# Output tiles of six chunks stored plainly, expert additions in halves, one entry gather, state copies on another engine

### What does this kernel compute?

```python
xn = layernorm(x)
# state-space block
u, v = split(xn @ in_proj_w.T + in_proj_b)
delta = softplus(u @ delta_proj_w.T)
B = u @ b_proj_w.T + b_proj_b                  # 8 groups x 16 states
uc = silu(causal_conv4(u))
h[t] = exp(delta[t] * A) * h[t-1] + delta[t] * uc[t] * B[t]   # scan over 2,048 tokens
y[t] = sum_n h[t, n] * c[n];  attn = y * silu(v)
# feed-forward block
shared = swiglu(xn @ w_shared_in) @ w_shared_out
w = top-2 weights of softmax(xn @ w_gate + gate_bias)
hid = swiglu(xn @ w1_shared)
routed = sum_e w[:, e] * (hid @ w2[e])
out = x + attn + shared + routed
```

### What was edited?

- Output tiles of chunks 0 to 5 are stored plainly from the SyncE queue. x of such a chunk is then added in one 2 MB transfer, HBM to HBM, that GpSimd issues after the eight stores of the chunk have landed. Chunks 6 and 7 keep the copy of x ahead and the adds.
- The adds (of the last two chunks and of the experts) go in halves of 512 columns, each half with a counter of its own. The output is seen as twice as many half rows for the expert adds.
- The 71 reads of entries and the casts of token numbers become one gather of 71 rows of 128 entries, two transposes on TensorE (`lt`) and four VectorE operations (`tk`).
- The 192 copies of the scan's last column into `state` move from GpSimd to ScalarE, at the same slots.
- Setup: the gate of chunk 0 comes earlier, the zero fills and the copies of x are issued later, and the weight conversions in HBM get `max_dma_last_dim=2048`.

```diff
         elif kind == "ou":
             free = on_act(a, ("ou",) + args)
-            on_pool(a + 1, ("add",) + args)
+            if c >= CADD:
+                on_pool(a + 1, ("add",) + args)
+            else:
+                sp.append((a + 1, ("ost",) + args))
+                if args[1:] == (1, 3):
+                    on_pool(a + 8, ("xacc", c))
...
-            if args[1] == 1:
-                on_pool(a + 1, ("eadd", c))
+            on_pool(a + 1, ("eadd",) + args)
...
-            on_pool(4 * i + 5, ("stt", i))
+            on_act(4 * i + 5, ("stt", i))
...
-        on_pool(t0 - 6, ("ent", e))
-        on_pool(t0 - 1, ("tk", e))
         on_pool(t0, ("gth", e))
...
+    on_pool(t0 + ES + 1, ("ent", 0))
...
-    for c in range(NCH):
-        sp.append((128 * c - 100 if c else -60, ("xcp", c)))
+    for c in range(CADD, NCH):
+        sp.append((128 * c - 200, ("xcp", c)))
+    sp.append((100, ("init",)))
...
+                    elif kind == "ost":
+                        c, hh, i = key[1:]
+                        n = 8 * c + 4 * hh + i
+                        s.wait_ge(S.ac_ou, n + 1)
+                        t0 = TC * c + 128 * i
+                        s.dma_start(out_h[t0:t0 + 128, TC * hh:TC * (hh + 1)], ost[:, n % 2, :]
+                                    ).then_inc(oss[n % 2], 16)
...
                             if n >= 2:
-                                sc.wait_ge(S.s_add, 16 * (ADD_POS[("add",) + ou_key(n - 2)] + 1))
+                                nm, val = ost_done(n - 2)
+                                sc.wait_ge(SEM[nm], val)
                             sc.activation(ost[:, n % 2, :], bank(key), AF.Copy).then_inc(S.ac_ou, 1)
+                        elif kind == "stt":
+                            sc.wait_ge(S.s_scan, 4 * c + 4)
+                            r0 = 4 * c % R_H
+                            m0 = 4 * (c % 32)
+                            sc.activation(state[:, m0:m0 + 4], h[:, r0:r0 + 4, TC - 1], AF.Copy
+                                          ).then_inc(S.ac_stt, 1)
...
+                        elif kind == "xacc":
+                            g.wait_ge(S.os0, 64 * (c + 1))
+                            g.wait_ge(S.os1, 64 * (c + 1))
+                            if c > 0:
+                                g.wait_ge(S.s_xa, 16 * c)
+                            g.dma_start(out_h[TC * c:TC * (c + 1), :], x_h[TC * c:TC * (c + 1), :],
+                                        accum_op=ALU.add, max_dma_last_dim=2048).then_inc(S.s_xa, 16)
...
-                            g.indirect_dma_start(ent[:, c % 8, :], None, lst_h[:, :], off(eidx[:, c:c + 1])
-                                                 ).then_inc(ens[c % 8], 16)
+                            g.indirect_dma_start(ent[0:NB, :], None,
+                                                 lst_h.rearrange("(a b) f -> a (b f)", b=128),
+                                                 off(ridx[0:NB, 0:1])).then_inc(S.s_ent, 16)
...
-                            g.wait_ge(S.ac_em, 2 * c + 2)
-                            g.wait_ge(S.s_xcp, 16 * NCH)
-                            g.wait_ge(S.s_add, 16 * ADD_POS[key])
-                            g.indirect_dma_start(out_h[:, :], off(toki[:, c % 8:c % 8 + 1]),
-                                                 eout[:, c % 2, :], None, compute_op=ALU.add
-                                                 ).then_inc(S.s_add, 16)
+                            hh = key[2]
+                            g.wait_ge(S.ac_em, 2 * c + hh + 1)
...
+                            g.wait_ge(ads[hh], 16 * ADD_POS[key])
+                            g.indirect_dma_start(out_h.rearrange("t (a f) -> (t a) f", a=2),
+                                                 off(toki[:, hh, c:c + 1]),
+                                                 eout[:, c % 2, TC * hh:TC * (hh + 1)], None, compute_op=ALU.add
+                                                 ).then_inc(ads[hh], 16)
```

More of the change, by code:

```diff
@@ L33 @@
 NB = NTOK * 2 // 128 + E - 1
-ES = 14
-LROWS = E * NTOK + 1024
+ES = 16
+LROWS = E * NTOK // 128 + 8
+CADD = 6
 STAGE7 = 128 * 7
@@ L64, in wanted_items @@
         w.append((b + 62, "bp", (c,)))
-        w.append((b + 17, "gt", (c,)))
-        w.append((b + 38, "rk", (c,)))
+        w.append((b + 17 if c else -65.5, "gt", (c,)))
+        w.append((b + 38 if c else -52, "rk", (c,)))
     room = [q for q in range(78, STAGE7 - 10) if not 74 <= q % 128 < 94]
@@ L82, in wanted_items @@
         w.append((t + 5.0, "em", (e, 1)))
+    w.append((STAGE7 - 12, "lt", (0,)))
     w.sort(key=lambda x: x[0])
@@ L206, in build_plan @@
             free = on_act(a, ("ou",) + args)
-            on_pool(a + 1, ("add",) + args)
+            if c >= CADD:
[4 more added lines that the diff above has]
+                    on_pool(a + 8, ("xacc", c))
+        elif kind == "lt":
+            for n in range(4):
+                free = on_dve(a + n, ("tk", n))
         elif kind == "xe":
@@ L348, in bank_done @@
         return "ac_ou", 8 * a[0] + 4 * a[1] + a[2] + 1
+    if kind == "lt":
+        return "dv_tk", 4
     if kind == "xe":
@@ L374, in piece_done, with ost_done @@
     return "pe_ou", 8 * a[0] + 4 * a[1] + a[2] + 1
-ADD_POS = {key: n for n, key in enumerate(k for _, k in POOL_L if k[0] in ("add", "eadd"))}
+ADD_POS = {}
+for _h in range(2):
+    _seq = [k for _, k in POOL_L if k[0] in ("add", "eadd") and k[2] == _h]
+    ADD_POS.update((key, n) for n, key in enumerate(_seq))
+    N_ADD = len(_seq)
 STT_POS = [0] * (NSCAN // 4)
-for _n, _i in enumerate(k[1] for _, k in POOL_L if k[0] == "stt"):
+for _n, _i in enumerate(k[1] for _, k in ACT_L if k[0] == "stt"):
     STT_POS[_i] = _n + 1
-def ou_key(n):
-    return n // 8, n // 4 % 2, n % 4
+def ost_done(n):
+    c, hh, i = n // 8, n // 4 % 2, n % 4
+    if c < CADD:
+        return ("os0", "os1")[n % 2], 16 * (n // 2 + 1)
+    return ("s_ad0", "s_ad1")[hh], 16 * (ADD_POS[("add", c, hh, i)] + 1)
 G_POS = {}
@@ L397 @@
 NPER = 66
-T_LT, T_IB, T_IB2, T_KC, T_P, T_E0 = 0, 64, 64 + NB, 64 + 2 * NB, 96 + 2 * NB, 97 + 2 * NB
-NTAB = 105 + 2 * NB
+T_LT, T_IB, T_KC, T_P, T_E0 = 0, 64, 64 + NB, 96 + NB, 97 + NB
+NTAB = 105 + NB
 def pack_inputs(inp):
@@ L475, in pack_inputs @@
     out["ktab"] = kt
-    lst = np.zeros((LROWS, 2), f)
-    lst[:, 1] = NTOK + np.arange(LROWS) % 128
+    lst = np.zeros((LROWS, 128, 2), f)
+    lst[:, :, 1] = NTOK + p[None, :]
     out["lst0"] = lst
@@ L503, in build @@
     hid_h = dint("hid", [NTOK + 128, 512], F32)
-    lst_h = dint("lst", [LROWS, 2], F32)
+    lst_h = dint("lst", [LROWS * 128, 2], F32)
     sem_names = """
-    sx0 sx1 s_ks s_kp s_kt s_wu0 s_wu1 s_wd0 s_wd1 s_wbp s_wgt s_w10 s_w11 s_w12 s_w13 s_ws0 s_ws1 s_ws2 s_ws3 s_w2c s_xcp s_pad
-    pc0 pc1 pc2 pc3 pc4 pc5 rp0 rp1 rp2 rp3 rp4 rp5 rp6 rp7 br0 br1 s_bst s_dst0 s_dst1 us0 us1
-    sc0 sc1 hs0 hs1 en0 en1 en2 en3 en4 en5 en6 en7 gt0 gt1 wl0 wl1 s_add
+    sx0 sx1 s_ks s_kp s_kt s_wu0 s_wu1 s_wd0 s_wd1 s_wbp s_wgt s_w10 s_w11 s_w12 s_w13 s_ws0 s_ws1 s_ws2 s_ws3 s_w2c s_xcp s_pad s_lst
+    pc0 pc1 pc2 pc3 pc4 pc5 rp0 rp1 rp2 rp3 rp4 rp5 rp6 rp7 br0 br1 s_bst os0 os1 s_xa s_dst0 s_dst1 us0 us1
+    sc0 sc1 hs0 hs1 s_ent gt0 gt1 wl0 wl1 s_ad0 s_ad1
     s_scan s_exp s_dbu
[L511 to L514, removed]
+    pe_y pe_xt pe_u pe_bp pe_gt pe_rk pe_dl pe_cv pe_v pe_si pe_hd pe_ou pe_lt pe_xe pe_em
+    ac_set ac_xn ac_xt ac_u ac_bp ac_ge ac_de ac_dl ac_ct ac_vt ac_st ac_ht ac_stt ac_ou ac_xe ac_em
+    dv_set dv_bn dv_g dv_cv dv_v dv_z dv_s dv_m dv_hs dv_hm dv_et dv_tk
+    po_set po_lx po_ln po_halo po_du
     """.split()
@@ L573, in build @@
         pidx = T("pidx", [128, 2, 2, 4], U32)
[L574 to L577, removed]
+        ridx = T("ridx", [128, 1], U32)
+        old = win[:, 0].rearrange("p k m -> p (k m)")
+        toki = old.bitcast(U32)[:, 0:3 * NB].rearrange("p (a b) -> p a b", a=3)
+        widx = old.bitcast(U32)[:, 3 * NB:4 * NB]
+        wrow = old.bitcast(F32)[:, 4 * NB:5 * NB]
         kset = z[:].rearrange("p a b -> p (a b)")[:, 0:NSET]
@@ L583, in build @@
         etmp2 = xn[:].rearrange("p a b -> p (a b)").bitcast(F32)[:, 0:8 * NB]
-        ecol = xtok[:, 0, NTAB:NTAB + 24 + 5 * NB]
+        ecol = xtok[:, 0, NTAB:NTAB + 48 + 3 * NB]
+        ent = xtok[:, 0, 640:896]
         rows = [hrow[:, 0, :], hrow[:, 1, :]]
@@ L614, in _ @@
                 s.dma_start(xtok[:, 1, :], x_h[128:256, :]).then_inc(S.sx1, 16)
+                s.dma_start(kper[:], kper_h).then_inc(S.s_kp, 16)
                 s.dma_start(kset, kset_h).then_inc(S.s_ks, 16)
[L616 to L620, removed]
+                s.dma_start(lst_h.rearrange("(a b) f -> a (b f)", b=128),
+                            lst0_h.rearrange("a b f -> a (b f)")).then_inc(S.s_lst, 16)
                 for slot, key in SP_L:
@@ L676, in _ @@
                                     ).then_inc(uss[n % 2], 16)
+                    elif kind == "init":
```

(86 more changed lines are left out.)

40 lines of the change are left out of this document (15 added, 25 removed).

### Where does the old version spend its time?

One profiled execution on the slowest core, in us unless ns is written; L12 is line 12 of the kernel. 1 busy time (PEld: TensorE's weight loads), 2 busy tenths in 40 slices (PEclk: granted clock), 3 DMA queues, 4 the chain that ended last, 5 costly groups with the idle time before them and its releaser, 6 DMA issues.

```text
span 2595.3 us, 36621 instructions; the slowest of 8 cores (2557.7 to 2595.3 us)
## 1 busy us (share of the span) xinstructions
PE 1713.8 (66%) x8408; PEld 727.8 (28%) x8408; DVE 1577.1 (61%) x1781; ACT 1207.8 (47%) x1852; POOL 1770.8 (68%) x1886
## 2 busy tenths in 40 slices
PE   2405767686668576777976776788677566666665
PEld 1102323232224132323332332333233223222222
DVE  2007959885979498888979979899876530000000
ACT  2205655454645454565665547556555332222222
POOL 4007868675868586787877768787888765556554
PEclk9756979897889778988998988899888778888788
DMA  9995575978588766647565663754576656767775
GB/s 179 113 126 177 128 125 141 182 128 138 154 182 129 128 161 180 100 118 186 124 122 152 164 98 110 175 116 116 158 206 149 142 129 125 162 139 159 158 161 94
DMA packets 156193, 371.90 MB, mean 143 GB/s; under 512 B 28656, under 2 KB 46192, under 8 KB 152368
## 3 DMA queue, kind: packets, MB, share of 16 engines
q1 hardware_dynamic: 112000, 229.36, 35.9%
q0 software_dynamic: 43984, 140.20, 31.3%
HBM read 438.35 MB, written 123.28 MB: 216 GB/s over the span
## 4 chain that ended last, share of the span: by engine, by line
DMA 36%; issue 20%; DVE 17%; POOL 12%; another core or an unknown queue 6%; ACT 4%; PE 2%; SPq 1%; DVEq 1%; POOLq 0%; ACTq 0%
DMA out<-xtok,toki 15%; DMA out<-ost 12%; DVE h L873 11%; POOL dbu L1144 9%; DMA ring<-wsb 2%; DMA xtok<-x 2%; ACT pA L731 2%; DMA rep<-dud 1%; DMA dud<-du 1%; DVE du L1055 1%; DMA brep<-bd 1%; DVE smid L1088 1%; DVE hrow L1106 1%; DMA ent<-lst,eidx 1%
## 5 line engine op out<-in xcount | busy, mean ns | idle before, releaser
L1144 POOL TENSOR_TENSOR dbu<-rep,brep 128x512 bf16<-128x512 bf16 x1024 | 1193.7, 1249 | 146.3 <-DVE h L873 127.3
L873 DVE TENSOR_TENSOR_SCAN h<-pA,state,dbu 128x512 bf16<-128x512 f32 x768 | 947.8, 1267 | 221.3 <-POOL dbu L1144 149.5
L731 ACT ACTIVATE pA<-rep,acol 128x512 f32<-128x512 bf16 x1024 | 704.2, 691 | 677.2 <-DVE h L873 661.3
L1291 PE MATMUL pG<-xnT,ring 128*128 128x512 bf16 x1536 | 393.8, 406 | 87.8 <-DMA ring<-wsb 42.1
L1411 PE MATMUL pG<-w1s,xn 128*128 128x512 bf16 x1136 | 337.2, 462 | 117.2 <-DMA w1s<-w2b,widx 96.5
L873 DVE TENSOR_TENSOR_SCAN h<-pA,dbu 128x512 bf16<-128x512 f32 x256 | 300.1, 1205 | 48.4 <-POOL dbu L1144 26.8
L1284 PE MATMUL pY<-h,csel 128*32 128x512 bf16 x1024 | 111.0, 422 | 261.8 <-DVE h L873 255.6
L1378 PE MATMUL pG<-w1s,xnT 128*128 128x512 bf16 x1024 | 267.3, 409 | 20.2 <-DVE v_s L1062 8.1
L836 ACT ACTIVATE xtok<-pG,ent 128x512 f32<-128x512 f32 x142 | 92.7, 682 | 328.5 <-DMA out<-xtok,toki 194.1
L1291 PEld LDWEIGHTS pG<-xnT,ring 128*128 128x128 bf16 x1536 | 148.5, 103 | 293.0 <-issue 162.7
L1256 POOL DMA_INDIRECT out<-xtok,toki x71 | 115.0, 1620 | 153.5 <-DMA out<-xtok,toki 120.0
(11 more groups left out here) (121 smaller groups left out, 1725.6 us busy)
## 6 DMA issues: line engine op xcount, KB each, us to landing
ring<-wsb SPq DMA_DIRECT2D x256, 256.0 KB, 7.0
rep<-dud SPq DMA_DIRECT2D x256, 256.0 KB, 7.1
brep<-bd SPq DMA_DIRECT2D x64, 512.0 KB, 9.1
xtok<-x SPq DMA_DIRECT2D x32, 512.0 KB, 6.3
out<-ost POOLq DMA_DIRECT2D x64, 256.0 KB, 5.7
w2b<-w POOLq DMA_DIRECT2D x32, 512.0 KB, 8.5
wsb<-wst POOLq DMA_DIRECT2D x4, 2048.0 KB, 91.6
dud<-dlt SPq DMA_DIRECT2D x16, 512.0 KB, 4.2
```

The source lines that it names most:

```text
L731: sc.activation(pA[:, k % R_DA, :], rep[:, rr % R_REP, 0, :], AF.Exp, scale=acol[:, col:col + 1]).then_inc(S.s_exp, 1)
L873: v.tensor_tensor_scan(h[:, k % R_H, :], pA[:, k % R_DA, :], dbu[:, k % R_DB, :], 0.0 if c % 4 == 0 else state[:, si:si + 1], ALU.mult, AL ...
L1144: g.tensor_tensor(dbu[:, k % R_DB, :], rep[:, rr % R_REP, 1, :], brep[:, n % 2, ng, :], ALU.mult).then_inc(S.s_dbu, 1)
L1291: ins = t.matmul(bank, lhs[:, 128 * kc:128 * (kc + 1)], xnT[:, c % 2, kc, :], start=(kc == 0), stop=(kc == 7))
```

### What were the times without the change?

| what | value |
|---|---|
| time, median of 3 runs | 2583.79 us (2583.52 to 2588.87) |
| the profiled execution, its own time | 2596.88 us |
| its span on the slowest core | 2595.3 us (the cores: 2557.7 to 2595.3) |
| TensorE busy, matmuls | 1713.8 us, 66% |
| VectorE busy | 1577.1 us, 61% |
| ScalarE busy | 1207.8 us, 47% |
| GpSimd busy | 1770.8 us, 68% |
| chain of work that ended last: expert adds / output adds / scan / dbu | 15% / 12% / 11% / 9% |

### What was predicted before the run?

The prediction took the scan, where GpSimd waits for output adds to land, and the tail of expert tiles as the bounds. From 2584 us it took 110 (scan), 55 (tail) and 10 (start): about 2410 us, range 2325 to 2495.

### Did it help?

The edit saved 4.8% of the run time.

The changed kernel takes 2464.27 us, the median of 5 runs (2460.98 to 2475.72), against 2583.79 us before: a ratio of 0.952, with an interval of 0.9485 to 0.9554. That is 119.5 us less, where 174 were forecast; the time lies inside the stated range. The profiled execution took 2475.72 us.

A forecast was written before the change was run, and what follows sets the result against it.

The forecast's parts named there:

- The main cause: Scan: GpSimd, running its list in order, idles until the output add before has landed; up to 139 us of that goes.
- The scan: VectorE's recurrence and GpSimd's dbu feeding each other until about 2195 us; forecast gain about 110 us, scaled to 1,980 us.
- GpSimd's 185.5 us of waits: Scan: GpSimd's idle time before 28 of the 64 output adds; 48 adds leave, so up to three quarters goes.
- the 137 us that VectorE waited for dbu and state copies: Scan, 350 to 1740 us: of VectorE's 165 us idle before scans, 80 for dbu and 57 for state copies.
- 57 us of VectorE's waits: Scan, 350 to 1740 us: VectorE's idle time put down to the state copies, which also leave GpSimd.
- The tail: Expert tiles ending the span: 49 adds took 395 us; halves in two chains overlap transfers, floor about 330, gain counted 55.
- the second issue: Tail: halving brings a second add issue on GpSimd, while the entry gather and cast leave it; no size given.
- TensorE's wait for w2: Tail: TensorE's 82.1 us of waiting for w2 stay, counted as 82 in the floor of about 330 us.
- The start: Start of the kernel: the change may give 10 us.
- The x transfers: Scan: six added x transfers still make GpSimd wait, put at 5 us each and included in the 110 us.
- The way to slower: Stores block SyncE ahead of rep loads, x transfers hold GpSimd 20 us or more per chunk; about 2640 us; slower 0.07.

### Why the forecast had the right direction and too large a gain

**The main cause is the one forecast: GpSimd no longer stands in its list until an output add has landed.** With all 64 output adds put back alone, the kernel took 2551.34 us, 87 more than the changed kernel, and chunks 0 to 5 took 1382 us, as before (1386; changed 1315). With only the waits between these adds then taken away, it took 2490.45. So 61 of the 87 us are the wait. The rest was not told apart: it may be the adds' issue on GpSimd, their hold on the two output buffers, or a cost that the forecast did not name, that GpSimd's dbu itself ran longer beside the adds (1297 ns each without the waits, 1169 in the changed kernel).

**The scan was put at 110 us and gave 81** (1869 to 1788 us from the first scan to the end of the last, means of the cores; 88 us on cores 4 to 7 alone). Some of the difference is spread: kernels with the same program up to chunk 7 took 9 to 23 us less for chunks 0 to 5 than this trace. The sum itself is not clear. Three quarters of GpSimd's 185.5 us of waits, less six x transfers at 5 us, give 109 us; the 137 us that VectorE waited for dbu and state copies, scaled to 1,980 us as the text says, give 195; and the scan of that core was 1,890 us long, not 1,980. The gain was counted over all eight chunks, but chunk 7 gave nothing (258 and 259 us). There expert tiles already run beside the scan and GpSimd itself is the bound: its dbu shows 0.6 us of idle. The reads that left it there were paid for by the second add of each tile. And VectorE still waited 70.5 us for dbu on core 6 between 350 and 1740 us.

One cause was named wrongly in this term, though its wait did go: 57 us of VectorE's waits were put down to the state copies. Put back on GpSimd alone, the copies changed nothing that can be measured (2475.12 us, a ratio to the kernel before of 0.9522, where the change has 0.952), and VectorE waited 4.3 us for them. The copies had been late because GpSimd stood at an add ahead of them: with the adds back and the copies on ScalarE, VectorE waited 149.2 us for dbu and for no copy.

**The tail was put at 55 us and gave 29 after the last scan, and this is the step that failed.** It held that halves in two chains overlap two transfers, and it named the second issue without pricing it. There is some overlap: after the last scan, tiles went out about 6.8 us apart with halves and 7.3 with whole adds (core 6, without those at a change of expert). But an add of 128 half rows holds GpSimd 1.58 us, one of 128 whole rows 1.62. A tile then costs it two adds, two gathers of 1.00 and 1.05 and four gaps of 0.30, together 6.4 us: the wait for landing became a queue at the issuer. With whole adds put back alone the kernel took 2464.2 us, the same as with halves: 19 us lost after the last scan, 22 won in chunk 7. With one small read for each tile put back beside the halves, the kernel took 2528.62 us, 64 more.

What the expert part gave came without the halves, by these stages. From the kernel before to the one with whole adds and the single gather, chunk 7 went from 258 to 237 us and the part after the last scan from 489 to 479, 31 us together; the halves then only moved 20 us from one stage to the other. That these 31 us are the reads and casts that left GpSimd is likely but only in part shown: with one read for each tile put back beside whole adds, chunk 7 took 252 us again, while the 18 us it added after the last scan come from its place in GpSimd's list.

The Trainium skill, "Perfetto Trace Analysis", section "Summary: the profiler window per engine type", says that the recorded time of a transfer issued by GpSimd is that of making its descriptors, not of moving data. The 1.58 us agree, since both sizes show the same time though their bytes differ by two. The Trainium skill, "DMA: Bandwidth & Descriptors", section "Anatomy of one DMA — SWDGE (gpsimd) path", calls that part small; here it sets the pace of the tail, and the measurement decides.

**TensorE's wait for w2 was expected to stay at 82 us.** It was 122.8 us on core 6 (65.1 on that core before). Loads at a change of expert still come late, and intervals of 9 to 18 us between tiles remain.

**The start was put at 10 us and gave nothing** (217 us to the first scan in both). **The x transfers were put at 5 us of GpSimd's wait each.** Core 6 shows 6.5 us before all six, and 1.42 us to issue one.

**The way to slower**, plain stores that block the SyncE queue ahead of the loads, did not make the kernel slower. (Its 2640 us does not follow from its terms: six chunks at 20 us on 2584 are 2704.) It may have left a trace: GpSimd's wait for the B rows (brep) was 55.3 us on core 6 between 350 and 1740 us. But this varies between cores and runs (1.4 us on core 4 of the same execution), and its cause was not tried.

### What carries over to other kernels?

When an engine takes its list in order, a wait for a transfer in that list is paid by everything behind it: first look for waits that the data do not need, since here dropping the order among adds to separate places gave 61 of the 87 us that moving the transfers gave. Before a transfer is split to overlap its halves, price its issue, which here was the same for half the bytes (1.58 and 1.62 us), and see in each stage whether the issuer is the bound. Where an issuer has slack on average, see how its list spaces the transfers: five in a row between two adds made 16 of 57 tiles 1 us longer. And do not add up waits by the producer they name: several can be one stall, seen from different instructions.

### What did the runs show of the hardware?

An indirect add issued by GpSimd of 128 half rows (2 KB each) takes about the same time as one of 128 whole rows (4 KB): 1576 ns against 1618. An indirect gather of 128 entries of 8 bytes takes 0.97 us, as long as one of 128 rows of 2 KB (0.99); the single gather of 71 rows of 1 KB took 1.90 us and stands for 71 of the former.

GpSimd's own arithmetic ran longer close behind the accumulating transfers that it had issued: a dbu took 1.15 us as a rule and 1.4 to 1.5 us up to some 12 us after an output add, and 1.41 us on average in chunk 7 beside the expert transfers. Why was not tried.
